# Global attention with its score operands kept on chip: four heads stacked in fp32r instead of bf16 parts through DRAM

## Chip, cores and metric

One Trainium2 chip, all 8 cores, one program. The metric is the device time in microseconds of the slowest core. Each core takes one half of the tokens of one of four batch items (two cores per item), but computes the first layers for all 1024 tokens of its item.

## The reference, cut to what matters

The whole is: two local-window transformer layers (`f0`), a layer norm, one global attention with 16 heads of width 8, a layer norm, and two local-window layers again (`f1`), each part with a residual. The change is in the global attention only:

```python
q, k, v = (split_heads(_binlinear(x, W, b)) for W, b in ((Wq, bq), (Wk, bk), (Wv, bv)))   # (B, H=16, T=1024, Dh=8)
att = einsum('bhtd,bhsd->bhts', q, k) * Dh ** -0.5
att = softmax(att, axis=-1)
y = einsum('bhts,bhsd->bhtd', att, v)
return _binlinear(y, Wp, bp)
```

## The kernel before, in words

A core runs phases one after another, each a block with its own semaphores, with a barrier between (`clear_semaphores`): `ffn_phase` f0, `project_phase`, `attention_phase`, `output_phase`, `ffn_phase` f1. TQ = 640 queries (5 tiles of 128, `NQ`) stand against 1024 keys (8 tiles, `NT`) on each core.

**Projection.** `project_phase` projects keys (two units of 512 tokens) and queries (256 and 384 tokens) in fp32 with all heads at once. Each result is split into three bf16 parts that add up to it: ScalarE takes the first (L1331), VectorE the rest and the second (L1360, L1363), GpSimd or VectorE the third (L1297). SyncE stores the parts to DRAM (`k_parts`, `q_parts`, L1411, L1415) and loads them back (`load_keys` L1438, `load_queries` L1445) with a head's 8 dimensions on 72 rows: 3 parts of the key by 3 of the query, `KROWS`. So `K` is 128 x 16 heads x 1024 and `Q[qc]` 128 x 16 x (256 or 384), in bf16; rows from 72 on hold ones in `K` and zeros in `Q`, except row 72 of `Q`, `MAX_ROW`, which takes the negated maximum of each query, so that a score comes out of TensorE with its maximum subtracted. The first four heads (a quad, index j) are loaded ahead of the others.

**Attention.** For each quad j and each of two query chunks qc (256 and 384 queries, `CHUNKS`) there are 8 steps, one for each key tile kt: 64 steps in all. A step is on TensorE: `scores` (L1580, four matmuls, 128 keys by the chunk's queries, into four PSUM banks `e_slot`), some uses of a ring of three PSUM banks (`fill`), `products` of the step before (L1590, probabilities by values with 9 output columns a head, fp32, at four places of 32 partitions of the bank `O`). ScalarE takes the exponentials, two heads in one instruction (L1628). The uses of the ring are "max" (L1562: one matmul of 128 queries by 512 keys, drained by VectorE with a maximum over 512, L1646; 160 of these), "rows" (the maxima of a chunk turned and copied to `m_rows`, L1567 and L1650, which a DMA of SyncE writes into `MAX_ROW` of `Q`, L1693), and "out" (the chunk's result turned, divided and put into `Y`). `combine` (L1667) takes the smaller of the two halves' negated maxima. The order of the ring is written out by `RingPlan`: 24 maxima before the first step (`LEAD`), then 3 or 2 for each step. TensorE, ScalarE and VectorE go through their lists in order; `rows_in` keeps the scores of a chunk behind its DMA.

Of the kernel before, what the change touches and what calls it, by code (L numbers as in the profile page):

```python
# [17 lines left out]
FP32 = mybir.dt.float32  # L18
FP32R = mybir.dt.float32r
# [20 lines left out]
PARTS = 3  # L40
KROWS = PARTS * PARTS * DH

MAX_ROW = KROWS
ONES_BF16 = float(np.array([0x3F803F80], np.uint32).view(np.float32)[0])
# [14 lines left out]
CHUNKS = [(0, NQ // 2), (NQ // 2, -(-NQ // 2))]  # L59

# [34 lines left out]
S_END = S_SEL + HALVES  # L95
# [22 lines left out]
def small_parameters(inputs, half):  # L118
# [18 lines left out]
    s[:, S_SEL + half] = 1.0  # L137
    return s
# [103 lines left out]
class LateWeights:  # L242
# [5 lines left out]
    def __init__(self, nc, m, ctx):  # L248
# [6 lines left out]
        self.wqkv = sb("wqkv", [P, 3 * INNER])  # L255
# [100 lines left out]
class EarlyNorm:  # L356
# [899 lines left out]

def project_phase(nc, m, XQ, vq, Q, K, scratch_q, scratch_k, stored_k, stored_q, stack_in):

    N = T // 512
    ctx = ExitStack()
    with ctx:
        def sb(n, shape, dt=FP32):
            return ctx.enter_context(nc.sbuf_tensor(f"prj_{n}", shape, dt))

        def sem(n):
            return semaphore(nc, m, ctx, f"prj_{n}")

        normed = m.normed
        normed_q = sb("normed_q", [P, TQ])
        first_part = sb("first_part", [P, 2, TQ])
        rest = sb("rest", [P, 2, 512])

        parts_k = sb("parts_k", [P, PARTS, T], BF16)
        parts_q = [sb(f"parts_q{qc}", [P, PARTS, count * P], BF16) for qc, (_, count) in enumerate(CHUNKS)]
        units = [(1, normed[:, n * 512:(n + 1) * 512], parts_k[:, :, n * 512:(n + 1) * 512]) for n in range(N)]
        units += [(0, normed_q[:, first * P:(first + count) * P], parts_q[qc][:, :, :]) for qc, (first, count) in enumerate(CHUNKS)]
        width = [512] * N + [count * P for _, count in CHUNKS]  # L1280

        last_tokens = slice(T - GCOLS, T)
        norm = LayerNorm(nc, m, ctx, "ln1b", lambda n: m.X[:, last_tokens], lambda n: normed[:, last_tokens], [GCOLS])
        split, chosen, chosen_x, qk_ready, part1, rest_ready, part2, part3, v_ready, v_done, k_ones, q_zeros, other_zeros = (
            sem(s) for s in ("split", "chosen", "chosen_x", "qk_ready", "part1", "rest_ready", "part2", "part3",
                             "v_ready", "v_done", "k_ones", "q_zeros", "other_zeros"))
        block = ctx.enter_context(nc.Block())


        qk_bank, v_bank = m.bank[4:7], (m.bank[7], m.bank[0])  # L1290

        def third_part(engine, ops, u):

            engine.wait_ge(part2, u + 1)
            if u:
                engine.wait_ge(part3, u)
            ops.tensor_tensor(units[u][2][:, 2, :], rest[:, u % 2, 0:width[u]], units[u][2][:, 1, :], ALU.subtract).then_inc(part3, 1)  # L1297

        @block.tensor
        def _(pe):  # L1300
            def project(u):
                which, tokens, _ = units[u]
                if u >= 3:
                    pe.wait_ge(rest_ready, u - 2)
                nc.tensor.matmul(qk_bank[u % 3][:, 0:width[u]], m.att_w[:, which, :], tokens, start=True, stop=True).then_inc(qk_ready, 1)

            def project_values(n):
                for i in range(4):
                    t = 4 * n + i
                    last = nc.tensor.matmul(v_bank[n][:, i * P:(i + 1) * P], normed[:, t * P:(t + 1) * P],  # L1310
                                            m.att_w[:, 2, :], start=True, stop=True)
                last.then_inc(v_ready, 1)

            norm.tensor_centre(pe, 0)
            for n in range(N - 1):
                project(n)
            norm.tensor_variance(pe, 0)
            for n in range(N - 1):
                project_values(n)
            pe.wait_ge(norm.normed, 1)  # L1320
            project(N - 1)
            for qc in range(len(CHUNKS)):
                pe.wait_ge(chosen, 1)
                project(N + qc)
            project_values(N - 1)

        @block.scalar
        def _(act):
            def take_first_part(u):
# [5 lines left out]
            for u in range(N - 1):  # L1335
                take_first_part(u)
# [502 lines left out]
```

## Time and profile before

| | |
|---|---|
| median of 3 runs | 581.43 us (581.05 to 581.92) |
| the profiled execution | 581.34 us |
| its span, slowest core (core 7) | 579.0 us |
| busy TensorE / VectorE / ScalarE / GpSimd, share of the span | 79% / 69% / 60% / 31% |
| projection phase begins | at 225.9 us of the span |
| first score of the attention | at 293.2 us |
| last product of the attention | until 417.1 us |

The profile is one execution, read on its slowest core. "Busy" is the time in which an engine runs an instruction; "idle before" is what it waited, and the arrow says for whom. Times in the timeline count from the span's start. One fp32 matmul is two records.

### The profile page before, as it was taken

What the parts mean: (1) busy time and instruction counts of PE and PEld (TensorE: products, weight loads), DVE (VectorE), ACT (ScalarE), POOL (GpSimd) and SP (SyncE); (2) the same over time, 40 slices, a digit from 0 to 9 for tenths busy, and PEclk for the clock granted to TensorE, in tenths of its full rate; (3) what the DMA queues carried; (4) which work ended last, traced back from release to release, by engine and by line L of the source; (5) the groups of instructions that cost most, each with busy time, mean ns of one, the idle gap of its engine ahead of it and who ended that gap; (6) DMA issues with size and microseconds to landing.
All of it is one profiled execution on the core that took longest, in us unless ns stands there. A gap on an engine that the chain in (4) does not pass through costs nothing. (4 is left out here: it accounts for less than half of the span.)

```text
span 579.0 us, 10907 instructions; the slowest of 8 cores (571.4 to 579.0 us)
## 1 busy us (share of the span) xinstructions
PE 455.3 (79%) x4267; PEld 288.1 (50%) x4267; DVE 397.7 (69%) x602; ACT 348.3 (60%) x570; POOL 177.1 (31%) x130
## 2 busy tenths in 40 slices
PE   4579899999998887152079999999866998798875
PEld 1356677767776765110033333433234676566663
DVE  1669889889789755763069888894038688758852
ACT  4355878787787674300036676667744587776764
POOL 1148957665655201500000000000004565145400
PEclk9598999999999997765579999999977799998997
DMA  7510010001100000311100000000001010000000
GB/s 227 184 37 20 20 30 20 19 20 26 33 19 21 10 2 0 117 63 82 76 16 1 2 1 1 1 1 2 0 2 37 19 28 21 19 19 20 15 3 17
DMA packets 8176, 18.14 MB, mean 31 GB/s; under 512 B 1294, under 2 KB 2830, under 8 KB 7910
## 3 DMA queue, kind: packets, MB, share of 16 engines
q1 hardware_dynamic: 8126, 17.45, 10.2%
q8 instruction: 34, 0.56, 0.4%
q14 instruction: 16, 0.13, 0.1%
HBM read 9.53 MB, written 1.61 MB: 19 GB/s over the span
## 5 line engine op out<-in xcount | busy, mean ns | idle before, releaser
L1628 ACT ACTIVATE att_probs<-psum 128x512 f32<-128x512 f32 (+1 forms) x128 | 83.1, 702 | 91.8 <-PE psum L1580 91.7
L1646 DVE TENSOR_REDUCE att_neg_half<-psum 128x1 f32<-128x512 f32 x160 | 102.5, 686 | 44.4 <-PE psum L1562 43.4
L669 POOL TENSOR_TENSOR f_h_low<-xs,f_h_high 64x256 fp32r<-64x256 f32 x16 | 11.2, 702 | 213.4 <-ACT f_h_high L928 212.8
L1580 PE MATMUL psum<-Q,K 128*128 128x256 bf16 (+1 forms) x256 | 47.4, 305 | 29.1 <-DMA Q<-att_m_rows 28.5
L1562 PE MATMUL psum<-K,Q 128*128 128x512 bf16 x160 | 57.1, 416 | 15.7 <-DMA Q<-q_parts 14.5
L687 POOL TENSOR_TENSOR f_rot<-f_rot 128x1024 f32<-128x1024 f32 x24 | 57.0, 2377 | 35.6 <-DVE f_rot L1083 35.1
L697 POOL TENSOR_TENSOR f_rot<-f_rot,f_rnorm 128x512 f32<-128x512 f32 x48 | 51.6, 1095 | 23.4 <-ACT f_rnorm L956 21.5
L679 POOL TENSOR_TENSOR f_rot<-f_rot,f_inverse 128x1024 f32<-128x1024 f32 x21 | 39.8, 1896 | 43.2 <-DVE f_inverse L1114 43.2
L716 PE MATMUL psum<-wqkv_high,f_h_high 128*128 128x512 f32 x72 | 36.6, 508 | 17.8 <-DVE f_h_low L669 10.2
L1580 PEld LDWEIGHTS psum<-Q,K 128*128 128x128 bf16 x256 | 22.5, 99 | 53.4 <-issue 30.8
L1590 PE MATMUL psum<-att_probs,vq 128*9 128x256 f32 (+1 forms) x512 | 46.7, 437 | 0.5 <-ACT att_probs L1628 0.5
L1562 PEld LDWEIGHTS psum<-K,Q 128*128 128x128 bf16 x160 | 15.9, 100 | 48.0 <-DVE att_neg_half L1646 25.3
L1109 DVE TENSOR_REDUCE f_total<-f_rot 128x8 f32<-128x1024 f32 x26 | 31.6, 1216 | 11.2 <-ACT f_rot L968 11.1
L1076 DVE TENSOR_TENSOR f_rot<-psum,tab 128x1024 f32<-128x1024 f32 x26 | 31.3, 1204 | 10.6 <-ACT f_sq L934 10.5
L764 PE MATMUL psum<-ident,f_rot 128*128 128x128 f32 x208 | 32.8, 296 | 6.6 <-POOL f_rot L697 6.3
L974 ACT ACTIVATE f_probsT<-psum 128x1024 f32<-128x1024 f32 x26 | 26.6, 1023 | 17.1 <-PE psum L793 17.1
L852 PE MATMUL psum<-f_hn_high,w_high 128*114 128x256 f32 (+1 forms) x84 | 27.0, 321 | 9.9 <-DVE f_hn L1136 4.3
L963 ACT ACTIVATE f_qkT<-psum 128x1024 f32<-128x1024 f32 x26 | 26.7, 1027 | 12.8 <-PE psum L764 12.8
L1146 DVE SCALAR_TENSOR_TENSOR f_u<-psum,b_all,f_u 114x256 f32<-114x256 f32 (+1 forms) x42 | 19.3, 463 | 21.1 <-ACT f_u L1008 21.0
L1083 DVE TENSOR_TENSOR f_rot<-psum,tab 128x512 f32<-128x512 f32 x52 | 33.2, 681 | 0.0
L934 ACT ACTIVATE f_sq<-psum 128x1024 f32<-128x1024 f32 x26 | 26.5, 1019 | 10.5 <-PE psum L718 7.8
L1098 DVE TENSOR_REDUCE f_neg_max<-psum 128x8 f32<-128x1024 f32 x26 | 31.6, 1217 | 1.6 <-PE psum L786 1.3
(161 smaller groups left out, 1112.8 us busy)
## 6 DMA issues: line engine op xcount, KB each, us to landing
f_v_mix<-f_v_cur SPq DMA_DIRECT2D x48, 128.0 KB, 2.3
K<-k_parts SPq DMA_DIRECT2D x3, 576.0 KB
late_base<-in_rot SPq DMA_DIRECT2D x1, 1024.0 KB, 10.2
su_wqkv<-in_wqkv SPq DMA_DIRECT2D x1, 768.0 KB, 7.4
late_wqkv<-in_wqkv SPq DMA_DIRECT2D x1, 768.0 KB, 15.1
k_parts<-prj_parts_k SPq DMA_DIRECT2D x3, 256.0 KB, 2.0
late_w<-in_w SPq DMA_DIRECT2D x1, 684.0 KB, 11.9
Q<-q_parts SPq DMA_DIRECT2D x1, 648.0 KB
```

The lines of the kernel that those rows point to most:

```text
L679: ops.tensor_tensor(probs, probs, inverse[:, n.s % 2, :].unsqueeze(2).broadcast_to([P, FH, P]), ALU.mult).then_inc(p_ready, 1)
L687: ops.tensor_tensor(rot[n.s % 4][:, :], rot[n.s % 4][:, :], rot2[n.s % 2][:, :], ALU.add).then_inc(add_done, 1)
L697: ops.tensor_tensor(qk, qk, rnorm[:, n.s % 2, i * FH:(i + 1) * FH].unsqueeze(2).broadcast_to([P, FH, FD]), ALU.mult).then_inc(done, 1)
L716: nc.tensor.matmul(out, high, w_high, start=True, stop=False)
L764: last = nc.tensor.transpose(pair(n)[:, i // 4, (i % 4) * P:(i % 4 + 1) * P], rot[n.s % 4][:, i * P:(i + 1) * P], m.ident[:, :])
L1083: last = nc.vector.tensor_tensor(dst[:, :, :, 32 * i:32 * i + 32], qk[:, :, :, 32 - 32 * i:64 - 32 * i], two[:, :, :, 32 * i:32 * i + 32], ...
L1098: nc.vector.tensor_reduce(most, scores, AX.X, ALU.max, negate=True).then_inc(max_ready, 1)
L1562: last = nc.tensor.matmul(bank[:, :], Q[qc][:, head(j, h), at], K[:, head(j, h), kc * 512:(kc + 1) * 512], start=True, stop=True)
L1580: last = nc.tensor.matmul(e_slot(e)[:, h % 2, 0:columns(qc)], K[:, head(j, h), kt * P:(kt + 1) * P], Q[qc][:, head(j, h), :], start=True, ...
L1590: last = nc.tensor.matmul(O[32 * h:32 * h + DH + 1, 0:columns(qc)], vq[:, kt, head(j, h), :], probs[:, g % 2, h, 0:columns(qc)], start=kt ...
L1628: nc.scalar.activation(probs[:, g % 2, 2 * e:2 * e + 2, 0:columns(qc)], e_slot(e)[:, :, 0:columns(qc)], ACT.Exp, scale=float(DH) ** -0.5). ...
L1646: last = nc.vector.tensor_reduce(neg_half[:, j, row, kc:kc + 1], bank[:, :], AX.X, ALU.max, negate=True)
```

## The change

**Projection without DRAM.** The weights of q and k are laid out in f0's last steps as `w_rows`: for each head four slots of 8 columns, three copies of the head's weights and one of zeros. One projection of four heads (fp32, 128 output rows, all tokens) then gives a stack in PSUM with 32 rows a head. The stack is made of three products: high by high, and low by high in both orders. ScalarE writes `high` (rounded to fp32r, with the sign -1 in the low slot), VectorE writes `rest` (the full value in the low slot, zero elsewhere), and VectorE (first two stacks) or GpSimd (the other six) adds both into `q_stack{j}` or `k_stack{j}`, in fp32r. Row 24 of a head is its maximum's row in the query stack and ones in the key stack. Nothing goes to DRAM; the `m_rows` DMA of a job, in fp32r now, is the only one left.

**Scores and maxima** are matmuls of 25 or 24 rows at partition 32h in fp32r. A maximum is taken over all 1024 keys in one VectorE instruction (80 instead of 160), over two PSUM banks; the ring has two slots of two banks instead of three of one bank, and `combine` is gone. Exponentials have three banks of their own, one head an instruction, eight buffers `probs`.

**Jobs.** Eight jobs (quad by 384 or 256 queries, the first quad beginning with the 256). A step of a 384 job is one key tile, a step of a 256 job two key tiles (512 columns a head): 48 steps. Within a step TensorE issues the scores of heads 0 to 2, half of the ring's uses, the products of the step before, the scores of head 3, and the other half.

**One phase.** Projection and attention are one phase. Stacks, values, maxima, rows and outs are all uses of the ring; the stacks of a quad stand 8 uses ahead of its first maximum. `AttentionPlan` puts 15 uses ahead of the first step (two stacks, 11 maxima, rows, values) and shares out the rest over the first 42 steps by the length of their exponentials. GpSimd chooses the residual `XQ`.

The core of the diff, cut:

```diff
-        self.wqkv = sb("wqkv", [P, 3 * INNER])
+        self.wqkv = m.spare
...
+        if step == 5:
+            pool.wait_ge(self.qkv_low, 3)
+            self.nc.gpsimd.memset(self.m.w_rows[:, :, :, PRODUCTS, :], 0.0)
...
-            self.nc.vector.tensor_copy(m.att_w[:, 0:2, :].rearrange("p i (d h) -> p i d h", d=DH),
-                                       m.bank[1][:, 0:2 * P].rearrange("p (i h d) -> p i d h", i=2, d=DH))
+            dve.wait_ge(self.late_weights.qkv_low, 3)
+            for i in range(2):
+                self.nc.vector.tensor_copy(m.w_rows[:, i, :, 0:PRODUCTS, :],
+                                           m.bank[1][:, i * P:(i + 1) * P].rearrange("p (h d) -> p h d", d=DH)
+                                           .unsqueeze(2).broadcast_to([P, H, PRODUCTS, DH]))
...
+GAP = 3
+STACK_AHEAD = 8
+E_BANKS, PROBS = 3, 8
...
+        self.cost = 4 * (0.11 + 0.00085 * self.keys * self.columns)
...
+        last_start = self.first_step[len(self.jobs) - 1] - 2
+        weights = [job.cost for job, _ in self.steps[:last_start]]
+        taken = ring.index(("rows", 0)) + 1 + GAP
+        self.before, self.fills = ring[:taken], []
+        for s, (job, kt) in enumerate(self.steps):
+            needed = ring.index(("rows", job.n)) + 1 + GAP
+            if s < last_start and kt == 0 and taken < needed:
+                self.fills[-1] += ring[taken:needed]
+                taken = needed
+            share = round((len(ring) - taken) * weights[s] / sum(weights[s:])) if s < last_start else 0
+            self.fills.append(ring[taken:taken + share])
+            taken += share
...
+        def finish_stack(engine, ops, n, done):
+            _, j, i = plan.stacks[n]
+            engine.wait_ge(ring_freed, plan.number[plan.stacks[n]] + 1)
+            ops.tensor_tensor(stacks[i][j][:, :], high[:, n % 2, 0:width[i]].bitcast(FP32), rest[:, n % 2, 0:width[i]],
+                              ALU.add).then_inc(done, 1)
...
+                    for kc in range(2):
+                        last = nc.tensor.matmul(ring(k)[:, kc * 512:(kc + 1) * 512], stacks[0][j][rows, qt * P:(qt + 1) * P],
+                                                stacks[1][j][rows, kc * 512:(kc + 1) * 512], start=True, stop=True)
...
+            def scores(s, h):
+                job, kt = steps[s]
+                u = 4 * s + h
+                rows = head_rows(h, MAX_ROW + 1)
+                if u >= E_BANKS:
+                    pe.wait_ge(e_done, u - E_BANKS + 1)
+                for i in range(job.keys):
+                    last = nc.tensor.matmul(e_bank(u)[:, i * job.columns:(i + 1) * job.columns],
+                                            stacks[1][job.quad][rows, (kt + i) * P:(kt + i + 1) * P],
+                                            stacks[0][job.quad][rows, job.tokens], start=True, stop=True)
...
+            for s, (job, kt) in enumerate(steps):
+                if kt == 0:
+                    pe.wait_ge(rows_in, 16 * (job.n + 1))
+                uses = plan.fills[s]
+                half = len(uses) // 2
+                for h in range(3):
+                    scores(s, h)
+                for use in uses[:half]:
+                    fill(use)
+                if s:
+                    products(s - 1)
+                scores(s, 3)
+                for use in uses[half:]:
+                    fill(use)
...
+                    last = nc.vector.tensor_reduce(neg_max[:, job.quad, row:row + 1], bank, AX.X, ALU.max, negate=True)
...
+            for job in jobs:
+                sp.wait_ge(ring_freed, plan.number[("rows", job.n)] + 1)
+                sp.dma_start(stacks[0][job.quad][MAX_ROW::32, job.tokens].rearrange("h (t q) -> h t q", q=P).bitcast(FP32),
+                             m_rows[0:job.rows, job.n, :].bitcast(FP32)).then_inc(rows_in, 16)
...
-            project_phase(nc, m, XQ, vq, Q, K, scratch_q, scratch_k, stored_k, stored_q, stack_in)
-            clear_semaphores(nc, m)
-            attention_phase(nc, m, vq, Y, Q, K, scratch_q, scratch_k, stored_q, stack_in)
+            attention_phase(nc, m, XQ, vq, Y)
```

## Rows read from the trace of the kernel before

**Rows 1.** The cores: span and mean granted clock.

```profile
core 7: 579.0 us, clock 0.904
```

**Rows 2.** Windows, core 7: busy time of PE, PEld, DVE, ACT, POOL; clock, DMA share, GB/s.

```profile
245.00:260.00 15.00, 8.56 (x17) 1.69 (x17) 9.53 (x17) 0.00 (x0) 0.00 (x0) 0.61 0.17 64
260.00:280.00 20.00, 3.98 (x8) 0.81 (x8) 5.64 (x11) 0.00 (x0) 0.00 (x0) 0.50 0.19 80
300.00:320.00 20.00, 19.14 (x150) 7.43 (x152) 19.05 (x36) 12.59 (x21) 0.00 (x0) 1.00 0.01 1
...
400.00:420.00 20.00, 17.09 (x141) 4.75 (x138) 0.92 (x4) 15.05 (x23) 0.00 (x0) 1.00 0.00 1
```

**Rows 3.** Waits from 225 to 294 us: total, times, longest.

```profile
PE psum L1580 <- DMA Q<-att_m_rows: 28.5, 1, 28.5
...
PE psum L1562 <- DMA Q<-q_parts: 14.5, 1, 14.5
```

**Rows 4.** Timeline around these two waits: start, length, engine, line.

```profile
250.06 3.61 PE L1562 MATMUL psum<-K,Q 128*128 128x512 bf16 x7 [14.52 <-DMA Q<-q_parts]
...
261.43 0.90 SPq L1693 DMA_DIRECT2D Q<-att_m_rows  x1
...
293.22 1.01 PE L1580 MATMUL psum<-Q,K 128*128 128x256 bf16 x4 [28.52 <-DMA Q<-att_m_rows]
```

**Rows 5.** Timeline of the projection phase.

```profile
228.74 0.69 ACT L1331 ACTIVATE prj_parts_k<-psum,small 128x512 bf16<-128x512 f32 x1 [1.32 <-PE psum L1305]
...
231.04 1.29 DVE L1349 TENSOR_SCALAR prj_first_part<-normed,small 128x640 f32<-128x640 f32 x1
231.06 1.13 PE L1305 MATMUL psum<-normed,att_w 128*128 128x512 f32 x2 [0.60 <-DVE normed L237]
...
232.37 0.89 DVE L1351 SCALAR_TENSOR_TENSOR prj_normed_q<-normed,small,prj_first_part 128x640 f32<-128x640 f32 x1
```

**Rows 6.** Timeline inside the attention: runs of maxima, exponentials of 384- and 256-query steps.

```profile
299.64 5.47 DVE L1646 TENSOR_REDUCE att_neg_half<-psum 128x1 f32<-128x512 f32 x9
...
319.17 1.51 ACT L1628 ACTIVATE att_probs<-psum 128x768 f32<-128x768 f32 x2 [0.66 <-PE psum L1580]
321.33 1.51 ACT L1628 ACTIVATE att_probs<-psum 128x768 f32<-128x768 f32 x2 [0.66 <-PE psum L1580]
...
369.11 1.08 ACT L1628 ACTIVATE att_probs<-psum 128x512 f32<-128x512 f32 x2 [0.44 <-PE psum L1580]
370.63 1.09 ACT L1628 ACTIVATE att_probs<-psum 128x512 f32<-128x512 f32 x2 [0.44 <-PE psum L1580]
```

**Rows 7.** Timeline: the last products of the phase, a wide step's.

```profile
416.29 0.83 PE L1590 MATMUL psum<-att_probs,vq 128*9 128x384 f32 x8 [0.51 <-ACT att_probs L1628]
```

**Rows 8.** Groups by line and shape: count, busy us, mean ns.

```profile
L1646 DVE TENSOR_REDUCE att_neg_half<-psum 128x1 f32<-128x512 f32 x160 | 102.5, 686 | 44.4 <-PE psum L1562 43.4
...
L1628 ACT ACTIVATE att_probs<-psum 128x768 f32<-128x768 f32 x64 | 48.4, 809 | 18.3 <-PE psum L1580 18.1
L1628 ACT ACTIVATE att_probs<-psum 128x512 f32<-128x512 f32 x64 | 34.7, 595 | 73.6 <-PE psum L1580 73.6
...
L1098 DVE TENSOR_REDUCE f_neg_max<-psum 128x8 f32<-128x1024 f32 x26 | 31.6, 1217 | 1.6 <-PE psum L786 1.3
```

**Rows 9.** Timeline of f0: fp32r matmuls of 256 columns, one behind the other.

```profile
205.04 0.28 PE L853 MATMUL psum<-f_hn_high,w_low 128*114 128x256 f32 x1
205.16 0.28 PE L855 MATMUL psum<-f_hn_low,w_high 128*114 128x256 f32 x1
```

**Rows 10.** Windows, f0's 64-row score matmuls at four places of the array.

```profile
196.40:197.70 1.30, 1.30 (x49) 1.06 (x48) 1.16 (x3) 0.07 (x1) 0.00 (x0) 1.00 0.05 13
```

**Rows 11.** Windows in the stage of maxima alone.

```profile
254.00:256.00 2.00, 1.38 (x4) 0.29 (x3) 2.00 (x4) 0.00 (x0) 0.00 (x0) 1.00 0.25 81
...
258.00:260.00 2.00, 1.84 (x4) 0.31 (x3) 2.00 (x4) 0.00 (x0) 0.00 (x0) 0.50 0.17 74
```

**Rows 12.** DMA issues: count, KB each, median us to landing.

```profile
f_v_mix<-f_v_cur SPq DMA_DIRECT2D x48, 128.0 KB, 2.3
```

More of the change, by code:

```diff
@@ L39 @@
 QUADS = H // 4
[L40 to L44, printed above, removed]
+SLOTS = 4
+PRODUCTS = 3
+MAX_ROW = PRODUCTS * DH
+LOW_SLOT = (1, 2)
 MASKED = -1e30
@@ L1493, in __init__ @@
-        self.after = [("out", QUADS - 1, 1)]
-        order = self.before + [use for step in self.steps for use in step] + self.after
+            for first, count in ((NARROW, WIDE) if j == 0 else (WIDE, NARROW)):
+                self.jobs.append(Job(len(self.jobs), j, first, count))
+        ring = [("stack", 0, 1), ("stack", 0, 0)]
+        for job in self.jobs:
+            ring += [("max", job.n, qt, h) for qt in range(job.first, job.first + job.count) for h in range(4)]
+            ring.append(("rows", job.n))
@@ new lines, in __init__ @@
+        for job in self.jobs[:-1]:
+            at = ring.index(("rows", job.n))
+            ring.insert(at + ROWS_AFTER, ring.pop(at))
+        ring.insert(ring.index(("rows", 0)) + 1, ("values",))
+        for j in range(1, QUADS):
+            firsts = [i for i, use in enumerate(ring) if use[0] == "max" and self.jobs[use[1]].quad == j]
+            for i in (0, 1):
+                ring.insert(firsts[0] - STACK_AHEAD, ("stack", j, i))
+        self.steps = [(job, kt) for job in self.jobs for kt in range(0, NT, job.keys)]
@@ new lines, in __init__ @@
+        self.first_step = {job.n: next(i for i, (other, _) in enumerate(self.steps) if other is job) for job in self.jobs}
+        last_start = self.first_step[len(self.jobs) - 1] - 2
[10 more added lines that the diff above has]
+            taken += share
@@ new lines, in attention_phase @@
+        jobs, steps = plan.jobs, plan.steps
+        normed = m.normed
+        normed_q, chosen_part = sb("normed_q", [P, TQ]), sb("chosen_part", [P, 2, TQ])
+        stacks = [sb(f"q_stack{j}", [P, TQ], FP32R) for j in range(QUADS)], [sb(f"k_stack{j}", [P, T], FP32R) for j in range(QUADS)]
+        high, rest = sb("high", [P, 2, T], FP32R), sb("rest", [P, 2, T])
+        probs = sb("probs", [P, PROBS, 512])
+        neg_max = sb("neg_max", [P, QUADS, 4 * NQ])
+        m_rows = sb("m_rows", [4 * max(job.count for job in jobs), len(jobs), P], FP32R)
@@ new lines, in fill @@
+                    pe.wait_ge(ring_freed, plan.number[("max", job.n, job.first + job.count - 1, 3)] + 1)
+                    last = nc.tensor.transpose(ring(k)[0:job.rows, 0:P], neg_max[:, job.quad, job.maxima], m.ident[:, :])
+                else:
+                    job = jobs[use[1]]
+                    pe.wait_ge(o_evicted, job.n + 1)
+                    for i in range(job.count):
+                        last = nc.tensor.transpose(ring(k)[:, i * P:(i + 1) * P], o_sb[:, job.n % 2, i * P:(i + 1) * P], m.ident[:, :])
@@ new lines, in products @@
+            def products(s):
+                job, kt = steps[s]
+                if kt == 0 and s:
+                    pe.wait_ge(o_evicted, job.n)
+                pe.wait_ge(e_done, 4 * s + 4)
+                for i in range(job.keys):
+                    for h in range(4):
+                        last = nc.tensor.matmul(O[32 * h:32 * h + DH + 1, 0:job.columns], vq[:, kt + i, 4 * job.quad + h, :],
+                                                probs[:, (4 * s + h) % PROBS, i * job.columns:(i + 1) * job.columns],
+                                                start=kt + i == 0, stop=kt + i == NT - 1)
+                last.then_inc(av_done, 1)
@@ L1659, in drain @@
[L1659 to L1668 removed]
+                    job = jobs[use[1]]
```

475 lines of the change are left out of this document (170 added, 305 removed).

## The prediction

> **What bounds the kernel now.** I read the cores first: the profiled execution took 581.34 us, its slowest core spans 579.0 us [rows 1], so 2.3 us lie around the span, and it stands 0.1 us under the median of 581.43. Everything ahead of 225.9 us and behind the output phase is nearly untouched by the change, so I sum only what lies between.
>
> The windows by stage come next [rows 2]. From 245 to 293 us TensorE is hardly busy and the DMA engines move 64 to 80 GB/s. From 300 to 400 us TensorE is busy nearly all the time and VectorE 0.95 at first; from 400 us VectorE has nothing to do and ScalarE sets the pace. The waits name the gap: 14.5 us of TensorE for the first load of `Q`, then 28.5 us for the DMA of `m_rows` [rows 3]. That DMA was issued at 261.43 and is 2 or 3 KB large, but the scores behind it begin at 293.22 [rows 4]; the nearest DMA on the same queue lands in 2.3 us [rows 12]. It sat behind the loads of `K` and `Q` for the other twelve heads, issued just ahead of it. So 43 us are waits for DMA, and the 64 steps then take 293.2 to 417.1 us, the end of the last products [rows 4, 7]: 123.9 us.
>
> In the steps I want to know TensorE's price. A 384-query step takes 2.16 us (from 319.17 to 321.33) and holds 4 score matmuls of 384 columns, three maxima of 512 and products of 4 x 384 columns in four passes, four heads side by side. That is 4608 columns, 1.92 us at the clock of 1.00 (2.4 GHz) that the window shows [rows 2, 6]. A 256-query step takes 1.52 us (369.11 to 370.63) for 3072 columns, 1.28 us. Both leave 0.24 us a step for the gaps. So TensorE bounds these steps; in the first job VectorE does, at 9 maxima in 5.47 us, 0.60 each [rows 6]. Summed by this price the 64 steps would take 115 us: 34.1 us of scores (16 heads x 8 tiles x 640 columns), 34.1 us of products, 29.0 us for the 136 maxima left, 15.4 us of gaps, 2.5 us of turning. The trace has 123.9, so 9 us are stalls that the sum does not see. I carry them over.
>
> **The start (a gain of 41 us).** Removed: the three parts, their stores and loads, both DMA waits, one barrier. Added, from 225.9 us on: the norm of the last 256 tokens ends at 231.0, where VectorE chooses (1.29 and 0.89 us) until 233.3 [rows 5]. The second half of the key projection takes 1.13 us behind the norm, to 232.2. ScalarE took 0.69 us for 512 columns with a bias, so about 1.1 for 1024, to 233.4. VectorE clears `O` and then needs about 1.2 us for `rest` and 1.2 for the sum (its instruction over 1024 columns is 1.217 [rows 8]), to 236.3. The query stack's 640 columns are projected meanwhile and cost VectorE two times 0.8, to 237.9. One maximum is two matmuls of 512, and the first reduction begins near 238.8. Eight maxima of the first job, one more, and the rows: 9 x 1.13 + 0.3, to 249.3. The DMA has a free queue: 2.3 us. `values` and two maxima hide behind it. First score at 252, against 293.2: 41 us less. Bounds: if each of the dozen steps in this chain loses 0.3 us more, 256; if clock and handovers are kind, 250. `keep_weights` in f0 copies 768 columns in place of 256; it lies ahead of a wait of VectorE, and I add 0.3 us (0 to 0.7).
>
> **The loop by engine.** VectorE: nine reductions of 512 in 5.47 us at 686 ns each overlap by 0.09; one of 1024 takes 1217 ns [rows 8], so 1.13 in a row. That is 80 x 1.13 = 90.4 against 160 x 0.60 = 96: a gain of 5 us and no more. ScalarE: two of 768 in 1.51 with 809 ns each are 0.70 apart, two of 512 are 0.49 apart [rows 6, 8]; 384 columns by the same line are 0.39. 128 x 0.39 + 64 x 0.49 = 81.3 against 64 x 0.70 + 64 x 0.49 = 76.2: ScalarE loses 5 us, and takes six stacks (1.0 and 0.65 us, 5 us) besides. TensorE: an fp32r matmul of 256 columns follows the other at 0.12 us [rows 9], one pass, as bf16; so scores, products and maxima keep their 34.1 us each. It gains 16 steps of gaps (3.8 us) and takes 1.7 + 1.1 us of fp32 projection for each of three quads (8.3 us).
>
> What is new is where a score matmul sits: 25 rows of the array instead of all. In f0 the score matmuls of 64 rows and 64 output columns lie on four places, and 48 records (24 matmuls, 8 x 256 columns in four passes, 3.4 us one after another) are through in about 1.2 us [rows 10]. So matmuls on different rows do run side by side. In the new step heads 0 to 2 follow each other on different rows, head 3 and the maxima are apart, and the two halves of a maximum share their rows. I take half of the scores' time as saved, 17 us; bounds 0 and 24 us. The Trainium skill, in "TensorE: Matmul & The Clock Gate", Part 3, states a measured speedup of 3.07 for four row tiles of 32; by that, an estimate, the scores would come down from 34.1 to 11.1 us. A view of this trace with 32-row tiles does not exist, and heads 0 to 2 alone could reach it.
>
> Now job by job, with the uses that the plan puts into each, the largest of the three engines (VectorE, TensorE, ScalarE): job 0, 13 maxima and two stacks: 16.8, 14.5, 10.0. Job 1, the same: 17.3, 18.2, 14.5. Job 2, 13 maxima: 15.4, 15.5, 12.9. Job 3, 6 and two stacks: 9.4, 11.7, 10.0. Job 4, 10: 12.0, 14.2, 12.9. Job 5, 10: 12.0, 10.7, 8.4. Job 6, 4: 5.2, 11.6, 12.9. Job 7: 0.5, 6.3, 8.4. The sum of the largest is 109.7 us; with scores one after another 120.7, with 24 us saved 107.0. To this go the 9 us of stalls of before. The stack uses are a wait of their own: VectorE stands at a stack until TensorE has projected (up to 1.7 us) and ScalarE, behind its exponentials, has written `high` (1.0); behind it the ring's second slot is held, and TensorE behind that. Two stacks of a quad cost VectorE some 4 us; in jobs 0 and 1 it is near the bound, in job 3 half hidden: 6 us (0 to 12). GpSimd's adds (1.2 us of VectorE's time a stack, more on GpSimd) end before the 8 uses between a stack and its first maximum are through (8 x 1.13 = 9 us); were they late by 2 us each quad, 6 us would come on top. Loop: 109.7 + 9 + 6 = 125 us, against 123.9. So the loop itself gives nothing: the maxima saved come back as stacks, exponentials and a ring of two.
>
> **The sum.** 581.3 - 41 + 1 + 0.3 = 541.6; I say 541.
>
> **Rivals.** (a) The rows overlap as far as they can and the stacks hide: 107 + 9 = 116, the end at 368 against 417, minus 49: 532. For it speaks [rows 10]. Chance 0.18. (b) The scores run one after another, and each change of shape is paid: 120.7 + 9 + 4 to 14 = 134 to 144 us, 552 to 562. For it: gaps of 0.24 us in each step of before, where only the products change the array's form; now stacks, turned rows and outs (21 uses, 5 us at that price) stand between row tiles too, and head 3 comes alone behind the products. "TensorEngine Tiling (Array Packing)", Key Properties, in the Trainium skill says that a change of tiling mode drains the engine; that speaks against the change, and by the gaps here it is this rival. Chance 0.26. (c) Slower: the clock. TensorE is granted 1.00 through the loop of before, but in the stage of maxima alone it swings between 1.00 and 0.50 (1.2 GHz) although VectorE never rests [rows 11]. If small tiles or a VectorE-bound ring leave the clock at the low level through the loop, TensorE's columns in the loop (102.3 less 4.7 for the 11 maxima ahead, 8.3 for stacks, 3 for turning: 109 us), less 17 for the overlap, double: 184, and with 48 gaps (11.5) and 9 of stalls 205 us, the end at 457, plus 40: 621. It decides against the change once about 40 us of TensorE's work run at the low level. Against it: the products of before have 9 output columns and the clock held; TensorE is busy nearly always. Chance 0.06. (d) The start does not come forward as far, because the serial chain of projection, stacks and first maxima runs at the low clock and is late by 10 to 20 us: 551 to 561. Chance 0.04. The likeliest, half the overlap and 6 us of stack stalls, 535 to 549: 0.46.
>
> **Range and chances.** 528 to 560 holds the likeliest, (a) and most of (b). A difference under 0.2% (1.2 us) can't be told from none in this kernel. Faster by more than that: 0.93; same 0.01; slower 0.06.
>
> **What would show it.** First score at 250 to 256 us of the span and no DMA wait over 3 us: the start. Reductions of 1024 at 1.13 us in a row: VectorE. Starts of heads 0 to 2 closer than 0.16 us: the overlap; at 0.16, rival (b). VectorE's idle time before the stacks' `rest`, 1.5 to 2.5 us each: the stalls. Clock at 1.00 from 255 us on: against (c). The forecast is wrong if the loop takes under 112 or over 140 us, or if the clock falls.

## The result and the profile after

The changed kernel takes 636.6 us (median of 5 runs, 636.06 to 642.83), the kernel before on the same chip 581.05 us (580.21 to 581.92): a ratio of 1.0952, with a 95% interval of 1.0933 to 1.0971. It is 55.6 us slower; the forecast was 541 us, 40 us faster. In the execution of 642.83 us four of the cores ran at a lower clock (0.75 to 0.76) than in the others, and the ratio leaves it out.

First the cores. The slowest core of the profiled execution is core 5:

```profile
core 5: 634.0 us, clock 0.793
```

The mean granted clock of the eight cores is 0.786 to 0.799, before 0.904 to 0.925 [rows 1]. Then the two ends of the loop, from the timeline of TensorE (start, duration, engine, line, tiles, shape):

```profile
254.59 0.47 PE L1456 MATMUL psum<-att_q_stack,att_k_stack 25*128 25x256 f32 x3
...
468.36 1.90 PE L1468 MATMUL psum<-att_probs,vq 128*9 128x256 f32 x16 [0.69 <-ACT att_probs L1532]
```

Before, the first score began at 293.2 and the last products ended at 417.1. Now it is 254.6 and 470.3. So the start came forward by 38.6 us, the loop grew from 123.9 to 215.7, by 91.8, and what lies behind it from 161.9 to 163.7, by 1.8: together +55.0, the difference of the two spans. All of the loss lies in the loop.

The windows of the loop, each with its length (then PE, PEld, DVE, ACT, POOL busy with their counts; granted clock; DMA share; GB/s):

```profile
255.00:280.00 25.00, 21.88 (x108) 9.29 (x105) 15.39 (x14) 10.23 (x18) 3.89 (x2) 0.67 0.00 1
280.00:300.00 20.00, 18.37 (x77) 7.67 (x77) 12.31 (x14) 6.88 (x16) 0.00 (x0) 0.50 0.00 1
...
320.00:340.00 20.00, 19.95 (x85) 7.42 (x83) 11.61 (x12) 9.22 (x21) 0.00 (x0) 0.50 0.00 1
340.00:360.00 20.00, 19.95 (x94) 8.19 (x91) 9.71 (x8) 10.56 (x22) 0.00 (x0) 0.50 0.00 1
...
400.00:420.00 20.00, 20.00 (x110) 8.94 (x102) 10.01 (x10) 9.07 (x18) 0.00 (x0) 0.50 0.01 1
```

The clock, 0.67 or 0.50 in these rows, is the value to read: 0.50 is 1.2 GHz, where the kernel before stood at 1.00, 2.4 GHz [rows 2]. Over the whole loop its mean is 0.56, before 0.98. TensorE is busy nearly all the time, as before; it does not wait, it is slow. VectorE and ScalarE, busy for about half of the time, now wait for it (total us, times, longest):

```profile
DVE att_neg_max L1549 <- PE psum L1429: 62.7, 47, 2.7
ACT att_probs L1532 <- PE psum L1456: 118.5, 70, 21.8
```

Narrow windows show where the clock does rise in this loop:

```profile
261.00:263.00 2.00, 2.00 (x21) 0.80 (x19) 1.34 (x1) 1.99 (x4) 0.00 (x0) 1.00 0.00 0
265.00:267.00 2.00, 1.08 (x10) 0.58 (x14) 2.00 (x3) 1.29 (x3) 1.46 (x2) 0.94 0.00 0
267.00:269.00 2.00, 2.00 (x24) 0.70 (x13) 1.13 (x1) 0.00 (x0) 0.48 (x1) 0.50 0.00 0
```

It is at 1.00 behind the projections of a stack (L1414), which use all 128 rows of the array. It is back at 0.50 after a stretch in which TensorE was busy for only 1.08 of 2 us and row tiles ran again; these windows don't tell which of the two let it fall.

A step of 384 queries with two maxima in the middle of the loop, and the start of the two steps behind it, in the timeline of TensorE:

```profile
342.65 0.68 PE L1456 MATMUL psum<-att_q_stack,att_k_stack 25*128 25x384 f32 x1
342.66 0.79 PE L1429 MATMUL psum<-att_k_stack,att_q_stack 24*128 24x512 f32 x1
342.66 0.69 PE L1456 MATMUL psum<-att_q_stack,att_k_stack 25*128 25x384 f32 x2
...
345.13 1.47 PE L1468 MATMUL psum<-att_probs,vq 128*9 128x384 f32 x8
346.53 0.68 PE L1456 MATMUL psum<-att_q_stack,att_k_stack 25*128 25x384 f32 x1
...
349.81 0.68 PE L1456 MATMUL psum<-att_q_stack,att_k_stack 25*128 25x384 f32 x1
```

Scores of three heads and one half of a maximum start within 0.01 us of each other: row tiles do run side by side. The eight products last 1.47 us here; on a core at 1.00 (the first experiment below) the same eight take 0.83. The step takes 3.88 us, the next one, with one maximum of 1024 keys, 3.28; before, a step took 2.16 [rows 6], for 4608 columns. The two hold 5120 and 4096 columns, one after another 4.27 and 3.41 us at 1.2 GHz without any gap. So the overlap is there, and the clock took more than it gave.

### The profile page after: what moved, and what is told of

Read it like the earlier page. It is cut to its first block and busy times, and to the rows that moved or that the text cites. A ratio compares the mean times of both kernels' runs of the same rounds, so it can differ in the third digit from the quotient of the medians.

```text
span 634.0 us, 10808 instructions; the slowest of 8 cores (629.5 to 634.0 us)
## 1 busy us (share of the span) xinstructions
PE 535.4 (84%) x4291; PEld 325.5 (51%) x4291; DVE 390.5 (62%) x511; ACT 358.2 (57%) x637; POOL 185.1 (29%) x137
## 5 line engine op out<-in xcount | busy, mean ns | idle before, releaser
L1532 ACT ACTIVATE att_probs<-psum 128x384 f32<-128x384 f32 (+1 forms) x192 | 90.1, 528 | 119.5 <-PE psum L1456 118.5
L1549 DVE TENSOR_REDUCE att_neg_max<-psum 128x1 f32<-128x1024 f32 x80 | 96.2, 1222 | 65.5 <-PE psum L1429 64.8
L1429 PE MATMUL psum<-att_k_stack,att_q_stack 24*128 24x512 f32 x160 | 86.0, 667 | 14.8 <-DVE att_neg_max L1549 5.9
L1456 PEld LDWEIGHTS psum<-att_q_stack,att_k_stack 25*128 25x128 f32 x256 | 38.7, 272 | 76.2 <-ACT att_probs L1532 40.0
L1468 PE MATMUL psum<-att_probs,vq 128*9 128x256 f32 (+1 forms) x512 | 74.5, 700 | 0.7 <-ACT att_probs L1532 0.7
L1456 PE MATMUL psum<-att_q_stack,att_k_stack 25*128 25x256 f32 (+1 forms) x256 | 71.0, 544 | 3.6 <-ACT att_probs L1532 3.2
L1429 PEld LDWEIGHTS psum<-att_k_stack,att_q_stack 24*128 24x128 f32 x160 | 38.5, 299 | 26.6 <-DVE att_neg_max L1549 16.3
L1405 POOL TENSOR_TENSOR att_k_stack<-att_high,att_rest 128x1024 fp32r<-128x1024 f32 x3 | 7.0, 2347 | 115.0 <-DVE att_rest L1556 115.0
```

The costliest lines, as they stand in the source:

```text
L1429: last = nc.tensor.matmul(ring(k)[:, kc * 512:(kc + 1) * 512], stacks[0][j][rows, qt * P:(qt + 1) * P], stacks[1][j][rows, kc * 512:(kc + ...
L1456: last = nc.tensor.matmul(e_bank(u)[:, i * job.columns:(i + 1) * job.columns], stacks[1][job.quad][rows, (kt + i) * P:(kt + i + 1) * P], s ...
L1468: last = nc.tensor.matmul(O[32 * h:32 * h + DH + 1, 0:job.columns], vq[:, kt + i, 4 * job.quad + h, :], probs[:, (4 * s + h) % PROBS, i * ...
L1532: nc.scalar.activation(probs[:, u % PROBS, 0:job.keys * job.columns], e_bank(u)[:, 0:job.keys * job.columns], ACT.Exp, scale=float(DH) ** ...
L1549: last = nc.vector.tensor_reduce(neg_max[:, job.quad, row:row + 1], bank, AX.X, ALU.max, negate=True)
```

## Experiments

Four theories stood. A: what decides the granted clock is how many rows of the array the matmuls use, and 24 or 25 of 128 keep it low. B: it is fp32r, or what comes with it. C: the clock falls because TensorE is held up by the small ring or by VectorE. D: the clock is not it, and the steps are slow by changes of shape. A kernel "on all rows" leaves out the separation of the heads: it forms the sum of four heads' scores, with as many columns and instructions as the changed kernel.

**Scores and maxima on all 128 rows.**

```diff
-                    rows = head_rows(h, MAX_ROW)
+                    rows = slice(0, P)
...
-                rows = head_rows(h, MAX_ROW + 1)
+                rows = slice(0, P)
...
-                                         ACT.Exp, scale=float(DH) ** -0.5).then_inc(e_done, 1)
+                                         ACT.Exp, scale=0.25 * float(DH) ** -0.5).then_inc(e_done, 1)
```

> The changed kernel, but every score and maximum matmul contracts over all 128 rows of the stacks in place of the 24 or 25 rows of its head (so a score is the sum of four heads' scores, with a quarter of the scale in the exponential; columns, instructions, waits and the ring stay as they are, but no two of these matmuls can lie side by side). Theory A (the clock is low in the loop because matmuls on 24 or 25 of 128 rows do not keep it up): the granted clock goes to 1.00 in the loop, the loop takes about 134 us in place of 216, the kernel about 555 us. Theory B (fp32r operands keep the clock low): clock stays 0.50, the overlap is lost as well, loop about 239 us, kernel about 660 us. Theory C (the ring of two slots and VectorE's pace leave gaps that let the clock fall): clock stays 0.50, 650 to 660 us.

573.5 us, ratio to before 0.9864 (0.9836 to 0.9893). The loop runs from 256.4 to 412.7, 156.3 us in place of 215.7. Windows:

```profile
280.00:300.00 20.00, 19.02 (x109) 10.55 (x109) 14.44 (x15) 10.95 (x25) 0.00 (x0) 0.91 0.00 1
...
340.00:360.00 20.00, 18.27 (x135) 9.93 (x135) 11.71 (x15) 12.18 (x27) 3.91 (x2) 1.00 0.00 2
```

The end of the loop:

```profile
411.64 1.05 PE L1468 MATMUL psum<-att_probs,vq 128*9 128x256 f32 x16 [0.69 <-ACT att_probs L1532]
```

Apart from the scale in the exponential nothing but the rows was changed, every matmul has the same columns, no scores run side by side any more, and it is 63 us faster (636.6 - 573.5). It is also 18 us above the 555 expected; "The rest of the loop" below comes back to that. A step of one maximum, from 322.53, one of two, and the start of the next, in the timeline:

```profile
322.53 0.44 PE L1456 MATMUL psum<-att_q_stack,att_k_stack 128*128 128x384 f32 x1
...
324.69 0.44 PE L1456 MATMUL psum<-att_q_stack,att_k_stack 128*128 128x384 f32 x1
...
326.56 0.83 PE L1468 MATMUL psum<-att_probs,vq 128*9 128x384 f32 x8
327.32 0.44 PE L1456 MATMUL psum<-att_q_stack,att_k_stack 128*128 128x384 f32 x1
```

That is 2.16 and 2.63 us against 3.28 and 3.88 for the same uses. TensorE's busy share is no higher than in the changed kernel (18.27 of 20 against 19.95), and the ring and VectorE are as they were: C falls as the cause of the steady low clock, and A has its first support. A stretch of waiting does come before a fall here too: TensorE is busy for 1.14 of the 2 us from 270, and the clock is 0.50 from 274 to 276 us. But it comes back, and its mean over the loop is 0.97.

**The kernel before on 32 rows.** The reverse: its scores and maxima read rows 0 to 31 of `Q` and `K`, leaving out the part products in the other rows and the row of the maximum.

```diff
-... nc.tensor.matmul(bank[:, :], Q[qc][:, head(j, h), at], K[:, head(j, h), kc * 512:(kc + 1) * 512],
+... nc.tensor.matmul(bank[:, :], Q[qc][0:32, head(j, h), at], K[0:32, head(j, h), kc * 512:(kc + 1) * 512],
```

and the same in `scores`.

> The kernel before with one edit: its score and maximum matmuls contract over the first 32 rows of K and Q in place of 128, and so leave out most partial products and the row of maxima. Same columns, bf16, ring of three, DMA and waits. Theory A: the clock falls to 0.50 in the steps, which then take 200 to 225 us in place of 124, kernel 655 to 680 us. Theories B and C: nothing changes, 581 us.

674.0 us, ratio 1.1593 (1.1559 to 1.1628). Scores begin at 292.8 as before, and the last products end at 508.9 (506.16 + 2.75): a loop of 216.1 us against 123.9. A window, and the last products:

```profile
320.00:340.00 20.00, 20.00 (x78) 5.21 (x78) 10.22 (x19) 7.19 (x11) 0.00 (x0) 0.50 0.00 1
```

```profile
506.16 2.75 PE L1590 MATMUL psum<-att_probs,vq 128*9 128x384 f32 x16
```

Scores and maxima are in bf16 and all lie on the same 32 rows, so none run side by side; phases, ring and order are those of before; TensorE is busy for 20.00 of 20 us, so it waits for nothing, and the clock is 0.50 throughout the loop. The rows alone cost +92.2 us. Theory A had expected 655 to 680 us, and 200 to 225 for all steps; this is the strongest of the runs for it, and C falls again. D falls with it: no change of shape was added here beyond those of before. That the loop comes within 0.5 us of the changed kernel's 215.7 is chance: that one has six stacks inside, and overlap.

**bf16 stacks on 25 rows** (stacks and `m_rows` in BF16 instead of FP32R).

> The changed kernel with the stacks and the rows of maxima in bf16 in place of fp32r (rounded, so less exact), rows and everything else as they are. Theory B: clock 1.00 in the loop, which takes about 115 us, kernel about 540 us. Theories A and C: clock stays 0.50, kernel 625 to 637 us.

619.4 us, ratio 1.0655 (1.0624 to 1.0686). The clock stays low:

```profile
320.00:340.00 20.00, 19.91 (x93) 3.65 (x93) 11.86 (x13) 9.29 (x23) 0.00 (x0) 0.50 0.01 2
```

B falls as the cause of the clock. What fp32r costs besides shows in the groups of weight loads, here and in the changed kernel, both mostly at the low clock (total busy, mean ns of one):

```profile
L1456 PEld LDWEIGHTS psum<-att_q_stack,att_k_stack 25*128 25x128 bf16 x256 | 13.7, 102 | 84.7 <-ACT att_probs L1532 53.6 <-issue 30.1
```

```profile
L1456 PEld LDWEIGHTS psum<-att_q_stack,att_k_stack 25*128 25x128 f32 x256 | 38.7, 272 | 76.2 <-ACT att_probs L1532 40.0 <-issue 34.4
```

**Half the rows** (64 rows, the sum of two heads: `rows = slice(64 * (h // 2), 64 * (h // 2) + 64)` at both places).

> As the changed kernel, but score and maximum matmuls contract over 64 rows (two heads' rows, so a score is the sum of two heads' scores); heads 0 and 1 share rows, and so do 2 and 3. Theory A has a clock between that of 25 rows and that of 128 rows: 1.00 in part or all of the loop, 545 to 600 us. Theories B and C: clock 0.50 as with 25 rows, and a little slower than the changed kernel for the lost overlap, 640 to 650 us.

603.1 us, ratio 1.0374 (1.0259 to 1.049). The clock moves between the two levels, and its windows lie between them:

```profile
320.00:340.00 20.00, 20.00 (x82) 8.83 (x80) 10.33 (x12) 8.84 (x21) 0.00 (x0) 0.50 0.00 1
340.00:360.00 20.00, 16.71 (x103) 8.20 (x101) 8.49 (x10) 11.83 (x22) 2.73 (x2) 0.82 0.00 0
```

**Only the maxima, and only the scores, on all rows** (the first, and the second with the third, of the edits above).

> The changed kernel with only the maxima's matmuls on all 128 rows (so each maximum is that of the sum of four heads' scores); the score matmuls stay on 25 rows and may lie side by side. If rows in the array decide on the clock, it should be between the changed kernel's 0.50 to 0.67 and the full-row kernel's 0.91 to 1.00. If 1.00 holds, this is faster than the full-row kernel (573 us), since up to 17 us of scores overlap: 556 to 565 us. If it flickers, 575 to 610 us.

> The changed kernel with only the score matmuls on all 128 rows (sums of four heads' scores, exponentials at a quarter of the scale); the maxima stay on 24 rows. Same columns on full rows as with the maxima alone (34.1 us at the high level), but they lie in every step to the end, while the maxima end at step 39: clock high at least in the last steps; 575 to 610 us, no overlap to gain.

Maxima alone: 633.4 us (two executions, 631.74 and 635.07), the kernel before 581.6 beside it. Scores alone: 636.0 us, ratio 1.092 (1.0869 to 1.0972). Both are more than 20 us above what was expected. With maxima alone the clock of the slowest core reaches 0.98 in places and falls back:

```profile
340.00:360.00 20.00, 16.67 (x122) 7.44 (x120) 10.07 (x11) 12.03 (x23) 3.91 (x2) 0.98 0.00 0
360.00:380.00 20.00, 20.00 (x78) 7.59 (x74) 7.70 (x9) 7.97 (x18) 0.00 (x0) 0.50 0.00 1
```

The time is that of the slowest core, and with the maxima alone the cores differ widely in one and the same execution:

```profile
core 4: 589.0 us, clock 0.913
...
core 6: 629.6 us, clock 0.831
```

On core 4 the clock is 1.00 in most windows and the loop takes 172 us; on core 6 it takes 216. So where matmuls on few rows and on all rows alternate, the same program runs at either level, and each half alone does not hold the high clock on all cores.

These runs also show what the overlap is worth between matmuls on all rows. A step of one maximum with three scores side by side, where the clock was high (core 6):

```profile
340.32 0.45 PE L1456 MATMUL psum<-att_q_stack,att_k_stack 25*128 25x384 f32 x3
...
341.83 0.73 PE L1429 MATMUL psum<-att_k_stack,att_q_stack 128*128 128x512 f32 x2
342.49 0.51 PE L1456 MATMUL psum<-att_q_stack,att_k_stack 25*128 25x256 f32 x6
```

It takes 2.17 us, the same step with everything on all rows 2.16; with two maxima it is 2.83 on core 4 against 2.63. The scores overlap, and the step is no shorter: what they save goes into longer gaps, which lie at the changes between 25 and 128 rows. With the scores alone on all rows the overlap is gone: at a clock of 0.50 (from 353.6 to 363.6 us) its steps take 4.42 and 5.58 us, the changed kernel's 3.28 and 3.88. The higher mean clock of its loop, 0.71 against 0.56, only makes up for that.

**One head at a time on all rows.** All of the computation: the query stack has four copies, each with zeros in the other three heads' rows, and is multiplied with the whole key stack. The edit, cut:

```diff
+            nc.gpsimd.memset(q_heads[0][:, :, :].bitcast(FP32), 0.0).then_inc(zeroed, 1)
...
-                        last = nc.tensor.matmul(ring(k)[:, kc * 512:(kc + 1) * 512], stacks[0][j][rows, qt * P:(qt + 1) * P],
+                        last = nc.tensor.matmul(ring(k)[:, kc * 512:(kc + 1) * 512], q_heads[j][rows, h, qt * P:(qt + 1) * P],
```

> A version with all of the computation: the query stack is kept four times, each time with the rows of one head and zeros in the others, so scores and maxima contract over all 128 rows and still give one head's result. Cost against the full-row kernel (573.5 us): four adds of 32 rows in place of one (2.4 us at the start), four small DMAs for the rows of maxima in place of one (about 2 us at the first). Clock 0.91 to 1.00 in the loop; 575 to 580 us, 0.2 to 1% faster than the kernel before. If zeros in the rows count as no activity, the clock falls to 0.50 and it takes 640 to 660 us.

588.0 us, ratio 1.0095 (1.0059 to 1.0131), clock:

```profile
300.00:340.00 40.00, 38.16 (x236) 20.29 (x228) 29.17 (x29) 26.55 (x59) 8.57 (x5) 1.00 0.01 1
```

Rows of zeros serve as well as others: the clock is back (after 0.82 and 0.83 in the windows from 255 to 300 us), and 48.6 us with it (636.6 - 588.0). It isn't faster than before, and 14.5 us slower than the first experiment; 8 of these lie ahead of the first score (264.5 us against 256.4), where clearing and filling the stacks costs GpSimd and VectorE time:

```profile
229.99 6.64 POOL L1613 MEMSET att_q_heads<- 128x2560 f32 x3
230.45 6.52 DVE L1591 TENSOR_SCALAR att_chosen_part<-normed,small 128x640 f32<-128x640 f32 x1
```

That instruction of VectorE takes 0.55 us in the changed kernel.

**All rows, all stacks first** (the first experiment, and in addition):

```diff
-                ring.insert(firsts[0] - STACK_AHEAD, ("stack", j, i))
+                ring.insert(2 * j + i, ("stack", j, i))
```

> The full-row kernel (sums of heads, a quarter of the scale) with all eight stacks made before the first maximum, and so none inside the steps (GpSimd chooses XQ after them). It prices the stalls at the stacks. If they cost 6 us as the prediction had it: first score 8 to 10 us later, loop 156 us down to 150 less the stacks' own 8 us of TensorE work, kernel about 570 us. If they are the bulk of the 22 us that the loop takes beyond the serial sum of 134: loop near 130 us, kernel 556 to 560 us.

568.1 us, ratio 0.9755 (0.971 to 0.9801). The first score is at 270.8, 14.4 us later than in the first experiment, and the loop lasts 135.7 us (to 406.5) against 156.3: the loop is 20.6 us shorter without the six stacks among its steps. Some 4 us of that can be the clock, by an estimate: its mean over the loop is 1.00 here and was 0.97 there, and 156 x 0.97 is 151, not 156.

**All rows with bf16 stacks** (first and third experiment together).

> The full-row kernel (sums of four heads, a quarter of the scale) with stacks and rows of maxima in bf16. It prices fp32r itself at the high clock: a weight load of fp32r took 0.19 us there, of bf16 0.10 in the kernel before. If weight loads make the gaps of 0.45 to 0.5 us a step (0.24 in the kernel before), 48 steps give back about 10 us: 562 to 566 us. If they lie beside other matmuls, nothing: 573 us.

561.5 us, ratio 0.9648 (0.9626 to 0.9669); loop 143.7 us (252.7 to 396.45) against 156.3. So fp32r costs up to 12.6 us of the loop at the same columns; about 3 of these may be the clock, with a mean of 0.99 in this loop (143.7 x 0.99 = 142 against 151, an estimate). The weight loads of the first experiment are at 193 ns in the mean:

```profile
L1456 PEld LDWEIGHTS psum<-att_q_stack,att_k_stack 128*128 128x128 f32 x254 | 42.2, 193 | 37.9 <-ACT att_probs L1532 26.9 <-issue 6.3
```

**One head on all rows, second version.** All of the computation: stacks first, zeros of the later quads written after `chosen`, the heads' rows spread by DMA.

> All of the computation: the query stack of each head on 128 rows with zeros in the others, as before, but with all eight stacks ahead of the first maximum, the zeros of quads 1 to 3 written by GpSimd after VectorE has chosen the queries, GpSimd adding a whole query stack once and DMAs spreading it to the four heads. Against the full-row kernel with the stacks first (568 us) it pays 2.4 us for VectorE's four adds at the first quad and 2 us for four DMAs: 570 to 575 us, 1 to 2% faster than the kernel before.

576.6 us, ratio 0.9912 (0.9895 to 0.9929). With the rows filled, a version of the changed design does beat the kernel before, by 0.9%.

**The start without the change.** The kernel before, with only the DMA of `m_rows` issued by GpSimd instead of SyncE:

```diff
-                    sp.dma_start(Q[qc][MAX_ROW:MAX_ROW + 1, 4 * j:4 * j + 4, :].rearrange("a h (t q) -> a (h t) q", q=P),
+                    nc.gpsimd.dma_start(Q[qc][MAX_ROW:MAX_ROW + 1, 4 * j:4 * j + 4, :].rearrange("a h (t q) -> a (h t) q", q=P),
```

and, in a second kernel, also the loads of the second quad ahead of those of the last two, with semaphores of their own:

```diff
-            for i in range(PARTS):
-                load_keys(sp, i, slice(4, H), K, scratch_k, stack_in[2])
+            for heads, loaded in ((slice(4, 8), stack_in[2]), (slice(8, H), stack_in[3])):
+                for i in range(PARTS):
+                    load_keys(sp, i, heads, K, scratch_k, loaded)
```

> The kernel before with one edit: the small DMAs of the rows of maxima are issued by GpSimd in place of SyncE; all of the computation is there. It does a part of the change's start gain with the clock left alone. If the 28.5 us were a wait behind the loads of K and Q on SyncE's queue, the first score comes near 265 us in place of 293; the maxima of the second quad still wait for those loads until about 290, so of the 28 us some 15 to 28 are gained: 553 to 566 us. If the small DMA waits for the DMA engines themselves, whatever the queue, nothing changes: 581 us.

> The kernel before with the small DMAs issued by GpSimd, and with the loads of K and Q for the last twelve heads cut in two: the second quad's ahead, those of the last two quads behind them, each with its own semaphore. All of the computation is there. In the run with GpSimd alone TensorE still waited 13.8 us for the second quad's queries, until 293. If that is the loads' length, a third of them is there by about 262 us, the wait goes, and 10 to 14 us are gained on 570.4: 557 to 561 us. If the smaller packets make the loads slower, or the next quad waits instead, it stays at 565 to 570.

570.4 us, ratio 0.9811 (0.9783 to 0.9838), a little above the expected 553 to 566, and 557.3 us, ratio 0.9589 (0.956 to 0.9618), both with all of the computation. In the first, the wait of 28.5 us is one of 3.72, and a later wait takes part of the gain:

```profile
268.22 1.01 PE L1580 MATMUL psum<-Q,K 128*128 128x256 bf16 x4 [3.72 <-DMA Q<-att_m_rows]
...
293.18 0.58 PE L1562 MATMUL psum<-K,Q 128*128 128x512 bf16 x1 [13.76 <-DMA Q<-q_parts]
```

In the second that later wait is gone, and the scores begin at:

```profile
265.97 0.60 PE L1580 MATMUL psum<-Q,K 128*128 128x256 bf16 x4 [2.17 <-DMA Q<-att_m_rows]
```

It is the fastest kernel of this study that computes all of the reference: 4.1% under the kernel before, with its bf16 parts on 128 rows and the order of its loop untouched. That the small DMA passes the loads when it comes from another engine's queue agrees with the Trainium skill, "DMA: Bandwidth & Descriptors", Queues, rings and completion order: each DMA engine takes turns between the queue rows that have work.

## Why the prediction was wrong, step by step

**The step that failed** is the one that carried TensorE's clock of 1.00 over into the loop: columns at the price of before, with the clock left to rival (c) at a chance of 0.06. That rival gave 621 us and a loop of 205; measured were 636.6 and 215.7, at a mean clock of 0.56. Of its two causes, small tiles and a ring bound by VectorE, the runs show the first; VectorE waited for TensorE. Its argument was set aside by this: "the products of before have 9 output columns and the clock held; TensorE is busy nearly always". Both are true and neither excludes it. The products have few output columns but 128 rows; TensorE was busy and the clock fell all the same, in the changed kernel (19.95 of 20 us) and in the old kernel on 32 rows (20.00 of 20). The trace of before had only the short stretch of 64-row tiles [rows 10] at 1.00 and none of 32 rows, so that price was unknown, and it should have stood as a bound, not as a case of 0.06.

**The overlap, 17 us saved (0 to 24).** The mechanism holds: heads 0 to 2 start within 0.01 us. Its size can only be bounded, by estimates. A step with one and with two maxima takes 2.16 and 2.63 us on all rows at 1.00. At 0.50 that would be 4.32 and 5.26 if the gaps double with the columns, 3.87 and 4.76 if they don't; with row tiles it took 3.28 and 3.88. That is 0.6 to 1.4 us a step saved at the low clock, 0.3 to 0.7 at the high one, and 14 to 33 us over 48 steps, if the steps of 256 queries save as much. The forecast's 17 lies inside. But no run had this saving at the high clock: with all scores and maxima in row tiles the clock was low, and with the maxima on all rows the changes between shapes took it back. The Trainium skill states a measured speedup of 3.07 for four row tiles of 32 rows ("TensorE: Matmul & The Clock Gate", Part 3). No run here measures that by itself; in time, the loop in row tiles took 215.7 us and the one on all rows, one matmul after another, 156.3.

**The start, 41 us.** Measured 38.6. The first reduction stood at 237.97 (forecast 238.8); VectorE's reductions of 1024 followed each other more slowly than 1.13, as the timeline has it:

```profile
237.97 2.36 DVE L1549 TENSOR_REDUCE att_neg_max<-psum 128x1 f32<-128x1024 f32 x2 [1.37 <-PE psum L1429]
...
249.39 3.78 PE L1436 MATMUL psum<-att_w,normed 128*128 128x128 f32 x16 [0.94 <-DVE att_neg_max L1549]
```

Two take 2.36 us, and pairs start about 2.53 apart. The DMA of the rows was issued at 249.55, as forecast; but the first score stood in TensorE's list behind `values`, 3.78 us for 8 fp32 matmuls (16 records) at the low clock, and behind a maximum that waited until VectorE had drained them (1.22 us, until 254.43). The forecast had hidden both behind the DMA's 2.3. That moved it from 252 to 254.6, inside the bounds of 250 to 256.

**VectorE, 80 x 1.13 = 90.4 us.** The 80 are busy for 96.2 us, the 160 of before for 102.5 [rows 8]: 6.3 less, where 5 had been forecast. In a row they follow each other at 1.16 to 1.18 us (three in 3.48, two in 2.36), not 1.13. The term was about right; VectorE did not set the pace.

```profile
L1549 DVE TENSOR_REDUCE att_neg_max<-psum 128x1 f32<-128x1024 f32 x80 | 96.2, 1222 | 65.5 <-PE psum L1429 64.8
```

**The rest of the loop.** What the loop would have taken with the clock held is not shown. An estimate from the mean clock, 215.7 x 0.56, gives 121 us as a lower bound, since the 215.7 us at 0.56 hold waits for VectorE and ScalarE that would not shrink with it; the kernel on all rows, without overlap, took 156.3 (at 0.91 for its first 65 us). The forecast's 125 lies between. On all rows, with the clock mostly held, the time was 573.5, beyond the range as well. Against the forecast's own case without overlap, 120.7 + 9 + 6 = 136 us, the 156.3 is 20 us more, and there three terms were too small. The stacks cost up to 20.6 where 6 for stalls and 8.3 of TensorE's time had been put in: in the kernel on all rows VectorE waits 12.8 us in five pieces for ScalarE's `high` alone. fp32r costs up to 12.6 beyond its columns, put in at nothing: the forecast took the spacing of two matmuls from [rows 9] and did not look at the weight loads, of which each score matmul needs one. And a step has gaps of 0.45 to 0.5 us on all rows (2.63 us for 2.13 us of columns), not the 0.24 taken over from before. These terms overlap and do not add up to the 20 exactly.

**Stalls at stacks, 1.5 to 2.5 us each.** VectorE's waits in front of `rest` have three of more than 5 us instead, 5.5, 5.1 and 6.0:

```profile
DVE att_rest L1556 <- ACT att_high L1509: 9.0, 3, 5.5
DVE att_rest L1556 <- issue: 8.9, 2, 5.1
...
DVE att_rest L1556 <- PE psum L1446: 6.0, 1, 6.0
```

**The other rivals.** (a), all overlap and stacks hidden at 532, did not come about. (b), scores in series with drains between shapes, is not what made the time here. By its own loop of 134 to 144 us it should have read 551 to 561. A cost at changes of shape does show where the maxima alone lie on all rows: there, in the steps measured, it took back the whole overlap. (d), a late start, was 2.6 us instead of 10 to 20.

**What is shown and what is open.** Shown, from both sides and on all eight cores: the rows that the loop's matmuls use decide the clock here, at the same columns and order. Not shown is what measure of them switches it: 64 rows and mixed kernels moved between the levels, and no run separates the rows of one matmul from the mean over them, or the number of rows from the array being split into tiles at all. Also open is why one core of the mixed kernel held the high clock through most of its loop and another, at the same work, did not.

## What to carry to other kernels

Before packing small contractions into row tiles, look up the granted clock of a stretch that already runs such tiles, and where the trace has none, price the packed work at half the clock as well: it must win back a factor of two on all of TensorE's work around it, not only its own. Filling the idle rows, with zeros if need be, can be worth more than running tiles side by side. Half of a remedy can be none: with only the maxima filled, the slowest core, and so the time, stayed where it was. And before moving data on chip to be rid of a DMA wait, see what the DMA is queued behind: here issuing it from another queue and ordering the loads by use gave 24 us of the 43 without touching the loop.

## What the runs showed of the hardware that was not expected

- With scores and maxima on 24 to 32 rows TensorE was granted 0.50 in most windows of the loop, in some of them while busy for 20.00 of 20 us, in fp32r and in bf16; with the same columns on 128 rows 0.91 to 1.00 (means over the loop 0.56 and 0.97).
- With the maxima on 128 rows and the scores on 25, the cores of one execution had loops of 172 to 216 us at mean clocks of 0.89 to 0.64.
- At the high clock, three scores side by side among matmuls on all rows made a step no shorter: 2.17 us against 2.16.
- Zeros count as rows: three quarters of the query stack zero, and the clock was 1.00 from 300 to 340 us.
- A weight load of the scores (128 columns) took 272 ns in fp32r and 102 ns in bf16 at the low clock, and 193 ns in fp32r on all rows, mostly at the high clock.
- While GpSimd cleared `att_q_heads` for 6.64 us, one instruction of VectorE beside it took 6.52 us in place of 0.55. This agrees with the Trainium skill, "SBUF — State Buffer", Who interferes with whom: a `tensor_scalar` can be in a mode that shares a pair of ports with GpSimd, and whoever comes second is held.
